# TensorE's signals raised by a drain behind each group of products, in routing, expert units, linear attention and output

### What does this kernel compute?

```python
def ffn(x, gate_w, gate_b, w1, w2, w3):            # twice: L2_ffn, L3_ffn
    probs = softmax(einsum('bsd,de->bse', x, gate_w) + gate_b)
    top_probs, top_idx = top_k(probs, 2)            # 16 experts, 2 a token
    top_probs = top_probs / sum(top_probs)
    dispatch = sum(one_hot(top_idx, 16) * top_probs[..., None], axis=-2)
    h1 = einsum('bsd,edh->bseh', x, w1)
    h2 = einsum('bsd,edh->bseh', x, w2)
    expert_out = einsum('bseh,eho->bseo', silu(h1) * h2, w3)
    return einsum('bseo,bse->bso', expert_out, dispatch)

def linear_attention(x, qkv_w, qkv_b, lunchbox, proj_w, proj_b):
    q, v = split(x @ qkv_w + qkv_b)                 # 8 heads, read channel by channel
    attn = einsum('bhdn,dr->bhrd', q, lunchbox) * scale
    res = einsum('bhrd,bhdn->bhnd', attn, v)
    return reshape(res) @ proj_w + proj_b
```

### What does the change do?

Each group's last product no longer raises the semaphore. A drain of TensorE follows the group, and raises it. The waits of the other engines, and the order of all products, are as they were.

```diff
@@ route_tensor
-                ins.then_inc(self.tr_mm, 1)
+                pe.drain().then_inc(self.tr_mm, 1)
...
                 if t % 4 == 3:
-                    ins.then_inc(self.lg_mm, 1)
+                    pe.drain().then_inc(self.lg_mm, 1)
...
-        pe.matmul(ps[:, 7, :], K["ones"][:], m, start=True, stop=True).then_inc(self.ranked, 1)
+        pe.matmul(ps[:, 7, :], K["ones"][:], m, start=True, stop=True)
+        pe.drain().then_inc(self.ranked, 1)
@@ tensor: turn, up, down
-                ins.then_inc(self.turned, 1)
+                pe.drain().then_inc(self.turned, 1)
...
-                    ins.then_inc(done, 1)
+                    pe.drain().then_inc(done, 1)
...
-                ins.then_inc(self.down, 1)
+                pe.drain().then_inc(self.down, 1)
@@ stage_linear: channel_major, sums, value, project, turn
-                    ins.then_inc(xt_mm, 1)
+                    pe.drain().then_inc(xt_mm, 1)
...
-                    ins.then_inc(g_mm, 1)
+                    pe.drain().then_inc(g_mm, 1)
...
-                              xT[:, BC * (k % KP):BC * (k % KP + 1)].rearrange("p b n -> p (b n)"), start=True, stop=True
-                              ).then_inc(v_mm, 1)
+                              xT[:, BC * (k % KP):BC * (k % KP + 1)].rearrange("p b n -> p (b n)"), start=True, stop=True)
+                    pe.drain().then_inc(v_mm, 1)
...
                     if jj == 3:
-                        ins.then_inc(o_mm, 1)
+                        pe.drain().then_inc(o_mm, 1)
...
                     if step == 7:
-                        ins.then_inc(t_mm, 1)
+                        pe.drain().then_inc(t_mm, 1)
@@ stage_out
-                    ins.then_inc(mm, 1)
+                    pe.drain().then_inc(mm, 1)
```

### Where does the old version spend its time?

How to read it: one execution, slowest core, us unless ns; L and a number is a source line. 1 busy time by engine, 2 the same in 40 slices (tenths; PEclk the granted TensorE clock), 3 DMA queues, 4 the chain that set the end, 5 groups by cost and what they waited for, 6 DMA issues and landing times. The chain is left out here.

```text
span 1443.5 us, 12320 instructions
## 1 busy us (share of the span) xinstructions
PE 630.7 (44%) x3397; PEld 500.4 (35%) x3397; DVE 698.1 (48%) x1125; ACT 406.5 (28%) x688; POOL 573.6 (40%) x559
## 2 busy tenths in 40 slices
PE   4978602201403940293637635447230385129400
PEld 3867502101303840283213332113230384128300
DVE  6577497403403930299415597225640393029611
ACT  2442413201203820183103231112320383028200
POOL 0424150772773057301770005740067305740475
PEclk9989655555655965597558756758565596559655
DMA  3029100211323841283510000100222285128311
GB/s 85 5 46 366 32 0 1 84 51 47 102 62 99 252 145 33 62 243 94 83 26 5 0 1 33 50 35 0 65 92 71 96 255 152 35 66 256 91 40 35
DMA packets 126199, 118.91 MB, mean 82 GB/s; under 512 B 24917, under 2 KB 111525, under 8 KB 126147
## 3 DMA queue, kind: packets, MB, share of 16 engines
q1 hardware_dynamic: 56104, 54.93, 12.6%
q10 hardware_dynamic: 53659, 38.16, 9.2%
q0 software_dynamic: 16384, 25.20, 6.5%
HBM read 42.73 MB, written 44.04 MB: 60 GB/s over the span
## 5 line engine op out<-in xcount | busy, mean ns | idle before, releaser
L1029 POOL DMA_INDIRECT blocks_x<-L_ffnmhl,L_ffnslot x192 | 191.7, 998 | 222.3 <-DVE L_ffnslot L1282 164.7
L1041 POOL DMA_INDIRECT gy_last<-blocks_y,L_ffnslot x128 | 127.2, 994 | 191.1 <-POOLq L1756 152.7
L1098 PE MATMUL L_ffnps<-L_ffnxt,L_ffnwr 128*128 128x256 f32 x768 | 131.0, 321 | 154.6 <-issue 130.7
L1041 POOL DMA_INDIRECT L_ffngy<-blocks_y,L_ffnslot x128 | 123.5, 965 | 170.6 <-DMA blocks_y<-L_ffnyb 132.2
L1305 DVE TENSOR_TENSOR L_ffnhid<-L_ffngate,L_ffnps 128x512 f32<-128x512 f32 x96 | 65.5, 684 | 219.0 <-remote 198.5
L1098 PEld LDWEIGHTS L_ffnps<-L_ffnxt,L_ffnwr 128*128 128x128 f32 x768 | 112.8, 218 | 159.4 <-issue 133.9
L1109 PE MATMUL L_ffnps<-L_ffnwr,L_ffnhh 128*128 128x128 f32 x384 | 98.6, 288 | 135.9 <-DVE L_ffnhlo L1311 84.7
L1109 PEld LDWEIGHTS L_ffnps<-L_ffnwr,L_ffnhh 128*128 128x128 f32 x384 | 81.9, 213 | 140.3 <-issue 139.3
L1151 ACT CAST L_ffnwr<-L_ffnwb 128x640 fp32r<-128x640 f32 x96 | 69.8, 727 | 206.0 <-issue 68.3
L1521 PE MATMUL l_ps<-l_xT,l_wv 128*128 128x512 f32 x128 | 90.1, 798 | 67.5 <-DVE l_vg L1646 34.0
L1029 POOL DMA_INDIRECT blocks_x<-L_ffnlhl,L_ffnslot x64 | 64.6, 1010 | 134.5 <-DVE L_ffnslot L1282 115.3
(11 more groups left out here) (293 smaller groups left out, 1356.7 us busy)
## 6 DMA issues: line engine op xcount, KB each, us to landing
L_ffnwb<-WR SPq DMA_DIRECT2D x192, 160.0 KB
L_ffnxb<-blocks_x ACTq DMA_DIRECT2D x96, 256.0 KB
blocks_x<-zeros SPq DMA_DIRECT2D x2, 6144.0 KB, 29.9
blocks_y<-L_ffnyb ACTq DMA_DIRECT2D x96, 128.0 KB, 2.1
WR<-in_L_ffn_w SPq DMA_DIRECT2D x10, 512.0 KB
blocks_x<-L_ffnmhl,L_ffnslot POOLq DMA_INDIRECT x192
Xc<-in_x SPq DMA_DIRECT2D x4, 512.0 KB, 8.3
L_ffngy<-blocks_y,L_ffnslot POOLq DMA_INDIRECT x128
```

The costliest lines, as they stand in the source:

```text
L1029: pool.indirect_dma_start(self.XD[part], bass.IndirectOffsetOnAxis(self.slot[:, part, k, t:t + 1], 0), self.HL[part][:, t].rearrange("p a ...
L1041: pool.indirect_dma_start(self.GY[part][:, k, t], None, self.YD[part], bass.IndirectOffsetOnAxis(self.slot[:, part, k, t:t + 1], 0)).then_ ...
L1098: ins = pe.matmul(ps[:, bank + j % 2, slots], self.wr[:, j % 4, k, b, c0:c0 + HID], x[:, slots], start=(k == 0), stop=(k == 1))
```

### What were the times without the change?

| | |
|---|---|
| time, median of 3 runs | 1455.68 us (1443.99 to 1456.06) |
| the profiled execution's own time | 1445.29 us |
| its span | 1443.5 us |
| TensorE busy with products | 630.7 us (44%) |
| VectorE busy | 698.1 us (48%) |
| ScalarE busy | 406.5 us (28%) |
| GpSimd busy | 573.6 us (40%) |
| granted TensorE clock, mean | 0.675 |

### What was expected?

It took VectorE to set the pace in evenly running expert units, with TensorE nearly in balance, until four drains exceed the slack. 1455.7 + 34 + 7 + 3 + 2 = 1502 us, put at 1500 for uncounted slack; range 1464 to 1545.

### Did it help?

Change in run time: +23.1%.

| | before | after |
|---|---|---|
| time, median | 1455.87 us (1443.99 to 1461.45, 10 runs) | 1790.97 us (1784.53 to 1792.66, 10 runs) |
| ratio | | 1.2306 (1.227 to 1.2342) |
| span of the profiled execution | 1443.5 us | 1789.8 us |
| TensorE busy with products | 630.7 us | 915.7 us |
| VectorE busy | 698.1 us | 715.6 us |

The change makes the kernel 335 us slower. TensorE runs the same 3397 products and is busy 285 us longer with them; VectorE's busy time hardly moves. So the products themselves got longer.

The account below looks back on a forecast made before the run.

Parts of the forecast that it names:

- the sum: Whole kernel: 1455.7 + 34 (expert units) + 7 + 3 (linear attention, projection and turning) + 2 (routing, output) = 1502 us.
- TensorE has 0.27 us a unit to spare: Evenly running expert units: TensorE needs 2.26 us a unit, VectorE 2.53 us, so 0.27 us of drain time is hidden.
- A drain costs 0.20 us: Expert units: each drain exposes at least 0.17 us plus the weight load, 0.20 us in all; four are 0.80 us.
- 65 units run evenly: Expert units: about 165 us of nearly gapless running at 2.53 us each makes about 65 units that pay for drains.
- 30 in all: Expert units: the other 30 or so units wait for transfers, with TensorE mostly idle.
- the same sum: Expert units: four drains, 0.80 us, less 0.27 us of slack, give 0.53 us a unit; 65 x 0.53 = 34 us.
- Linear attention, 7 us: Linear attention: TensorE sets the period in about half of 64; a drain behind each value product adds 0.20 to 0.25 us.
- 3 us for the others: Projection and turning: their 24 drains add about 3 us.
- Routing and output, 2 us: Routing and output wait for VectorE's chains and GpSimd's gathers; drains delay a signal here and there, 2 us.
- The case for no loss: Expert units: drains under 0.07 us, four fit the slack, time stays at 1457 us; chance of within 1%, 0.18.

### Why was the prediction wrong?

The forecast was 1500 us, 1464 to 1545; it came out at 1790.97 us. The direction and the place were right: the loss lies mainly in the expert units, and linear attention pays a smaller share. The size was off, mostly by a step that isn't in the sum at all: what the drains do to the clock.

**The main cause: the drains keep TensorE at half clock (granted clock 0.50, where the kernel before reaches 1.00) through all the expert units, and cost their own stops as well.** With drains in the units alone the kernel took 1748.48 us beside 1451.57 us. With one burst of 64 more products in each half, to bring the clock up, it took 1644.74 us (one run), and an identical drained unit 3.92 us at full clock, against 6.20 us at half. The times of VectorE's last operation of a unit, from the ninth to the twenty-first of the first half, give the mean of 12 units. The kernel before, the one with drains only in the units, and the one with the burst:

```profile
475.03 0.68 DVE L1321 TENSOR_REDUCE L_ffnyb<-L_ffnps 128x256 f32<-128x512 f32 x1
...
506.99 0.68 DVE L1321 TENSOR_REDUCE L_ffnyb<-L_ffnps 128x256 f32<-128x512 f32 x1
```

```profile
496.62 0.69 DVE L1321 TENSOR_REDUCE L_ffnyb<-L_ffnps 128x256 f32<-128x512 f32 x1 [0.97 <-PEq L1111]
...
573.76 0.69 DVE L1321 TENSOR_REDUCE L_ffnyb<-L_ffnps 128x256 f32<-128x512 f32 x1 [0.82 <-PEq L1111]
```

```profile
493.62 0.69 DVE L1324 TENSOR_REDUCE L_ffnyb<-L_ffnps 128x256 f32<-128x512 f32 x1
...
543.33 0.69 DVE L1324 TENSOR_REDUCE L_ffnyb<-L_ffnps 128x256 f32<-128x512 f32 x1
```

They are 2.66, 6.43 and 4.14 us. So of the 3.77 us that a unit lost, 1.48 us (39%) is the stops at full clock, and 2.29 us (61%) is the clock. From the third to the last unit, the four halves have 84 intervals in all, and these took 283 us longer in the kernel after. Of this, that makes about 111 us and 172 us; the split is carried over from this half to the others. It counts the stops first, as they are what keeps the clock down. In the other order the clock weighs less: a unit took 2.53 us before, 4.20 us at half clock without stops (in the first microseconds of a stretch) and 6.20 us with both, so the clock alone is 1.67 us and the stops at half clock 2.00 us.

Step by step:

- *TensorE has 0.27 us a unit to spare, and VectorE sets the pace.* Right. With one drain a unit, which costs 0.40 us at full clock, TensorE's unit became 2.66 us and overtook VectorE's 2.53 us, and the kernel took 1470.31 us.
- *A drain costs 0.20 us: 0.17 us for the last product's flight and a little for the weight load.* Half of what it was. A stop costs 0.40 us at full clock and 0.50 us at half. The flight of 0.17 us (0.28 less 0.11 us) was there. Behind it TensorE was idle for 0.23 us more before the next product, at either clock; the weight load was little of that, as it began only 0.03 us ahead of the product (at 479.89 and 479.92 us in the run with one drain a unit). When TensorE waited for its own signal instead, the stop at half clock was 0.39 us; so at half clock the drain instruction is 0.11 us of it, and being held at all is the rest. The Trainium skill, page "TensorE: Matmul & The Clock Gate", under "Step-by-step: what each phase is for", says that the end of one product normally overlaps the start of the next; by its "Single matmul latency" an isolated bf16 product takes about 175 ns beyond the time of its columns. The 0.17 us that the trace shows for the last product's flight is close to that, but a whole stop costs over twice as much.
- *65 units run evenly.* It was nearly all 96: the 84 intervals from the third to the last unit of each half took 215.1 us in the kernel before, 2.56 us each. Only the first two units of a half wait long, not 30 in all. The slices of the page that show a 9 are only the ones that lie wholly within a stretch.
- *Corrected for these two, the same sum* gives 84 x (4 x 0.40 - 0.27) = 112 us for the units, close to the 111 us found for the stops. With the other terms as they were, the forecast would have been about 1580 us.
- *The clock.* The sum took every duration from rows at full clock and kept it there. The missing 172 us are this. In the kernel before TensorE works almost without a gap when a stretch begins (4.20 us a unit at half clock), and within two or three units the clock is 1.00. In the kernel after it pauses 0.23 us or more four times in 6.20 us, and in 84 intervals the clock never rises. The same page, under "A second HAM failure mode: psum-queue depth-cycling", tells of short idle times between groups of products that let the clock fall. The traces agree in part: pauses of mostly 0.23 to 0.5 us, the longest 0.8 us, four a unit, kept the clock from rising, and behind a burst it fell back in one half of four. But it didn't swing: once down, it stayed down.
- *Linear attention, 7 us for the value products' drains and 3 us for the others.* It lost 30 us. The clock stays up there (0.68 over the whole stage before, 0.67 after), but a value product's stop costs 0.33 us (some 11 us for 32 of them), and the other drains and the slower start come on top: the last 19 periods of the first half went from 37.3 to 48.5 us, 0.59 us each. How the rest of the 30 us divides was not taken apart, and part of it can be chance: the same distance is 270 to 299 us in the traces of the kernels without drains there.
- *Routing and output, 2 us.* The first unit's result came 22 us later. That wasn't taken apart. Among the kernels without drains in routing the same point lies between 381 and 394 us, and in one, with 16 more products a unit, at 464 us.
- *The case for no loss, a drain under 0.07 us,* didn't happen: the stops that were priced cost 0.33 to 0.50 us.

That the signals come later was not what costs: with drains that raise nothing, and the signals where they were, the kernel took 1746.54 us, as with the signals on the drains.

### What carries over to other kernels?

Where TensorE runs from group to group without a pause, price a stop with what the trace shows for one and not with a product's flight alone, and multiply by the groups of a unit before comparing with the slack; here one stop (0.40 us against 0.27 us to spare) was nearly free and four were not. Then ask in a second step at what clock the thinned-out loop will run: look at how the kernel before gets from half to full clock, and whether the changed loop could still do so, since the durations taken from rows at full clock grow if it can't (here TensorE's unit without stops from 2.26 to 4.20 us). A signal on the last product cost TensorE nothing that shows: the next group started 0.11 us after that product, as products inside a group do. A drain or a wait behind it belongs only where TensorE has nothing to do anyway.

### What did the runs show that was not expected?

- The clock has a memory. The same drained units ran 68 to 70 us at a granted clock of 1.00 once a burst of products had raised it, at 3.92 us a unit, and ran whole halves at 0.50 and 6.20 us when nothing had. In one of four halves it fell back after some six units, behind idle times much like those of the halves where it held. What made it fall there is open; this kernel ran once.
- More work can cost nothing: 16 more products of 256 columns in each of the 96 units took the clock in them from 0.50 to 0.97, and the kernel took 1739.76 us (one run), beside 1748.48 us without them.
- A drain is a little dearer than TensorE's wait for its own signal, 0.50 against 0.39 us a stop at half clock. What the remaining 0.11 us consist of was not tried.
